# Decoder layer on one core: the triangular solve in staggered blocks of 32 rows, and the first phase's normalised rows made by GpSimd

## The chip, the core and the metric

The kernel runs on one core of one Trainium2 chip. TensorE (PE), VectorE (DVE), ScalarE (ACT), GpSimd (POOL) and SyncE (SP) each work through their own list of instructions in order and meet at semaphores. SP issues nearly all DMAs. The metric is the device time in microseconds of one execution.

## The reference, cut to what matters

Four sequences of 1024 tokens of width 256 go through a layer: a gated delta rule with short and long convolutions, cross attention on 64 context rows with 16 heads, and a mixture of 8 routed experts (2 per token) and shared ones. The part that the change touches is the chunkwise delta rule. For one head, with unit keys k and scaled keys kb:

```python
A = jnp.where(strict_lo, kb @ jnp.swapaxes(k, -1, -2), 0.0)
Tinv = jax.scipy.linalg.solve_triangular(eye + A, jnp.broadcast_to(eye, A.shape), lower=True, unit_diagonal=True)
u = Tinv @ v
w = Tinv @ kb
...
u_i = u_i - w_i @ S
o_i = q_i @ S + attn @ u_i
S = S + jnp.swapaxes(k_i, -1, -2) @ u_i
```

q, k and v come from layer-normalised rows, `(x - m) / sqrt(v + eps)`, by three projections, a causal convolution of 4 taps and SiLU.

## The kernel before, in words

**Groups and tiles.** The 4096 tokens are 8 groups (NG) of 512; a group is 4 tiles (T, index t) of 128 tokens, and each tile has 4 heads (H). The kernel makes chunks of 128 rows out of the reference's 32-row chunks, so the inverse that it needs is that of a 128x128 unit lower triangular matrix for each tile and head.

**First phase (before about 190 us).** For each group i the rows are normalised, turned on PE (`hidden_rows`, `transpose_rows`, L410), projected six times (`project`, L427, j = 0 to 5), drained by ACT into `pre` with the first tap (L1005, L1012), convolved by DVE (`conv`, three `scalar_tensor_tensor` of 128x512 for each j, L1582) and put through SiLU by ACT (L1023). DVE makes the mean and variance (`hidden_stats`, L1546 and L1550), POOL the inverse square root (`norm_scale`, L1332 and L1333), DVE the rows (`hidden_rows`, L1556). In group i DVE's order is conv(i,0), the transposes of `spread(i-1)`, stats of group i+1, conv(i,1), rows of group i+1, conv(i,2) to conv(i,5), `halo(i+1)`. ACT may fill `pre` of the next group only after that halo. POOL also reverses the taps of the long filter by 61 small copies (L1347, L1350).

**SP's list in the first phase.** After the first loads SP waits for the reversed taps (`taps_reversed`), stores them (L2294), waits until they have landed, and issues 8 loads of taps for group 0 (L2302). Behind them stand the store of the turned rows (L2310), the load of the input rows of group 2 (L2249, `load_rows(i + G)`) and the stores of keys and values. Each later group repeats this from the 8 tap loads on.

**Bodies (about 237 to 1015 us).** `body(i, x, ahead)` runs the delta rule of group i with the cross attention of group i-1 (x) and prepares group i+1 (ahead). For the triangular inverse, POOL eliminates inside the 32x32 diagonal blocks (`front_steps`, L1452 and L1454, 62 dependent instructions), DVE and ACT spread the result (`front_compact` L1705, `front_blocks` L1084), and PE makes `NT`, the product that couples the blocks (`front_squares`, L667), and the first-phase rows `Y` (`front_product`, L676, drained by ACT). Then `solve(q)`, q = 1 to 3, takes `UW = Y - N UW` on all 128 rows: 16 matmuls of 128x128 (L697) and four DVE subtractions of 128x512 (L1958) a pass. Since N is strictly lower in blocks of 32 rows, three passes end it. The loops that follow multiply `UW` with keys and queries (`wa`, L730 and L731), and carry the state from tile to tile.

**What prepares the next group.** `front_values(i+1,t)` turns keys and values (L496, L498); `front_gram(i+1,t)` makes the Gram matrices (L508), which DVE masks (L1672, L1675); POOL copies their diagonal blocks (L1436), DVE broadcasts them (`front_units`, L1682), and then POOL's 62 steps run.

**Order.** All of it is written out by hand: nothing plans it.

## Time and profile before

| what | value |
|---|---|
| median of 3 runs | 1253.77 us (1248.85 to 1254.12) |
| the profiled execution's own time | 1255.41 us |
| its span | 1253.5 us |
| PE busy | 1082.3 us (86%) |
| DVE busy | 869.6 us (69%) |
| POOL busy | 561.2 us (45%) |
| ACT busy | 528.7 us (42%) |
| mean granted TensorE clock | 0.951 |

From the profile's page, the busy share in 40 slices of 31.3 us each:

```profile
PE   4988888788799899899899999999989888977793
DVE  4888885863676876866876776777788465545477
ACT  4767763504223513522532532432441245734561
POOL 4234334246126636645734833843750233343452
PEclk9988988889899999999999999999999888998997
DMA  6544442340101421230150160130110442323488
```

A digit 9 means busy for 90% or more of the slice. Matmuls are pipelined, so a busy PE is not PE at its peak, and idle time of an engine that nothing waits for costs nothing. The profiled execution is 1.6 us above the median of the runs.

### The profile page before, as it was taken

How to read it: one execution, taken by the hardware profiler on the slowest of the kernel's cores; microseconds unless marked ns; L12 is line 12 of the kernel's file. 1: busy time of each engine (PE TensorE's matmuls, PEld its weight loads, DVE VectorE, ACT ScalarE, POOL GpSimd, SP SyncE). 2: the span in 40 equal slices, each digit the busy share in tenths (PEclk: the TensorE clock that was granted, in tenths of full speed). 3: DMA queues.
4: the chain of work that ended last, by engine and by line, in shares of the span. 5: the costliest groups of instructions: out<-in, count | busy, mean ns of one | idle time of the engine just before them, and what ended most of it. 6: DMA issues, size and time to landing. Idle time of an engine off the chain costs nothing.

```text
span 1253.5 us, 24153 instructions
## 1 busy us (share of the span) xinstructions
PE 1082.3 (86%) x8466; PEld 830.5 (66%) x8466; DVE 869.6 (69%) x2268; ACT 528.7 (42%) x968; POOL 561.2 (45%) x998
## 2 busy tenths in 40 slices
PE   4988888788799899899899999999989888977793
PEld 1645567676677676686686687676677666766682
DVE  4888885863676876866876776777788465545477
ACT  4767763504223513522532532432441245734561
POOL 4234334246126636645734833843750233343452
PEclk9988988889899999999999999999999888998997
DMA  6544442340101421230150160130110442323488
GB/s 167 167 133 144 133 140 74 136 144 18 68 1 44 132 85 34 98 123 9 72 180 1 60 195 1 60 124 1 52 68 10 153 169 83 98 77 106 125 262 321
DMA packets 86789, 127.56 MB, mean 102 GB/s; under 512 B 28304, under 2 KB 62608, under 8 KB 84496
## 3 DMA queue, kind: packets, MB, share of 16 engines
q1 hardware_dynamic: 79472, 106.30, 26.9%
q0 software_dynamic: 7200, 19.74, 4.4%
q8 instruction: 69, 1.13, 0.4%
q14 instruction: 48, 0.39, 0.1%
HBM read 66.47 MB, written 59.55 MB: 101 GB/s over the span
## 4 chain that ended last, share of the span: by engine, by line
PE 42%; POOL 15%; DVE 8%; issue 6%; ACT 5%; another core or an unknown queue 3%; DMA 0%; ACTq 0%; SPq 0%; DVEq 0%; POOLq 0%
PE bank L697 7%; POOL arena L1452 6%; POOL arena L1454 6%; PE bank L508 2%; ACT arena L1084 2%; PE bank L667 2%; PE bank L763 2%; PE bank L548 2%; PE bank L753 2%; PE bank L915 2%; PE bank L562 2%; PE bank L676 2%; POOL orn L1469 2%; PE bank L574 2%
## 5 line engine op out<-in xcount | busy, mean ns | idle before, releaser
L989 ACT ACTIVATE arena<-bank 128x512 f32<-128x512 f32 (+2 forms) x358 | 186.7, 540 | 451.1 <-PE bank L574 121.9
L1516 POOL DMA_INDIRECT results<-arena x78 | 76.4, 979 | 106.2 <-DVE arena L2139 77.5
L1582 DVE SCALAR_TENSOR_TENSOR arena<-arena,param 128x512 f32<-128x512 f32 x144 | 106.3, 751 | 23.7 <-ACT arena L1012 20.2
L1452 POOL TENSOR_TENSOR arena<-arena 128x126 f32<-128x126 f32 (+22 forms) x217 | 91.2, 420 | 37.7 <-DVE arena L1682 22.2
L697 PEld LDWEIGHTS bank<-arena 128*128 128x128 f32 x768 | 92.9, 200 | 5.3 <-issue 4.3
L1454 POOL TENSOR_TENSOR arena<-arena 128x126 f32<-128x126 f32 (+22 forms) x217 | 87.2, 402 | 17.0
L1436 POOL COPY arena<-arena 32x128 f32<-32x128 f32 x128 | 51.7, 404 | 95.4 <-DVE arena L1672 89.5
L697 PE MATMUL bank<-arena 128*128 128x128 f32 x768 | 93.8, 283 | 0.0
L915 PE MATMUL bank<-arena 128*128 128x128 f32 x624 | 87.3, 286 | 0.0
L1388 POOL DMA_INDIRECT slots_x<-arena x64 | 63.1, 987 | 49.1 <-DVE arena L1878 31.9
L915 PEld LDWEIGHTS bank<-arena 128*128 128x128 f32 x624 | 80.0, 201 | 1.1 <-issue 1.0
L410 PE MATMUL bank<-const,arena 128*128 128x128 f32 x256 | 40.4, 309 | 45.0 <-DVE arena L1556 38.5
L1958 DVE TENSOR_TENSOR arena<-arena,bank 128x512 f32<-128x512 f32 x96 | 61.9, 682 | 24.5 <-PE bank L697 18.9
L2128 DVE TENSOR_TENSOR arena<-bank,arena 128x128 f32<-128x128 f32 x78 | 22.4, 288 | 69.5 <-remote 23.9
L922 PE MATMUL bank<-arena 128*128 x156 | 51.6, 414 | 21.6 <-DVE arena L2128 20.4
L410 PEld LDWEIGHTS bank<-const,arena 128*128 128x128 f32 x256 | 32.3, 157 | 55.8 <-DVE arena L1556 31.8
L1412 POOL TENSOR_TENSOR arena<-arena,rb 128x256 f32<-128x256 f32 x32 | 19.8, 619 | 109.6 <-ACT arena L989 109.6
L1672 DVE SCALAR_TENSOR_TENSOR arena<-bank,sc,const 128x128 f32<-128x128 f32 x128 | 38.6, 342 | 37.3 <-PE bank L508 37.3
L1768 DVE TENSOR_REDUCE top<-bank 128x8 f32<-128x512 f32 x64 | 43.8, 685 | 29.5 <-PE bank L565 22.4
L634 PE MATMUL bank<-arena 128*128 128x512 f32 x128 | 56.5, 593 | 0.0
L667 PE MATMUL bank<-arena 128*128 128x128 f32 x256 | 35.0, 302 | 20.3 <-ACT arena L1084 13.6
L427 PE MATMUL bank<-hsT,wt 128*128 128x512 f32 x96 | 51.0, 683 | 0.8 <-ACT hsT L989 0.8
(273 smaller groups left out, 2683.2 us busy)
## 6 DMA issues: line engine op xcount, KB each, us to landing
arena<-slots_x SPq DMA_DIRECT2D x78, 129.0 KB
slots_x<-rows_of_no_token SPq DMA_DIRECT2D x8, 1161.0 KB
xt<-x_in SPq DMA_DIRECT2D x16, 512.0 KB, 4.9
kq_T<-kq SPq DMA_DIRECT2D x8, 1024.0 KB, 3.8
kq<-kq_T SPq DMA_DIRECT2D x8, 1024.0 KB
arena<-results SPq DMA_DIRECT2D x32, 256.0 KB
arena<-ffn_in SPq DMA_DIRECT2D x7, 768.0 KB, 4.2
vT<-v_T SPq DMA_DIRECT2D x8, 514.0 KB
```

The source lines that it names most:

```text
L410: last = tr(o[:, t * P:(t + 1) * P], src[:, t, c * P:(c + 1) * P], ident)
L634: last = mm(o[:, :], w_[:, c, :], xnT[:, c, :], start=c == 0, stop=c == CK - 1)
L667: last = mm(o[:, (h % H) * P:(h % H + 1) * P], A[:, h, :], Tf[:, h, :], start=True, stop=True)
L697: last = mm(oo, NT[:, h, :], (Y if q == 1 else UW)[:, h, :], start=True, stop=True)
L915: last = mm(o[:, s_ * P:(s_ + 1) * P], gu_w[:, n % 2, s_, c, :], xTs[:, n % 2, c, :], start=c == 0, stop=c == CK - 1)
L989: free(act.activation(out_, in_, func, **kw), name)
L1388: pool.indirect_dma_start(slots_x[PART[i]][:, :], bass.IndirectOffsetOnAxis(ap=slot_at[:, i * T + t, k:k + 1], axis=0), xn_f[:, t, :], Non ...
L1452: own.link(pool.tensor_tensor(tmp, rows32[:, m0:, k].unsqueeze(2).broadcast_to([P, nm, k]), units[:, 0:k, k].unsqueeze(1).broadcast_to([P, ...
L1454: ins = pool.tensor_tensor(rows32[:, m0:, 0:k], rows32[:, m0:, 0:k], tmp, ALU.subtract)
L1516: pool.indirect_dma_start(results[:, :], bass.IndirectOffsetOnAxis(ap=dest[:, n % YS:n % YS + 1], axis=0), ys[:, n % YS, :], None).then_in ...
L1582: ins = V.scalar_tensor_tensor(cv[:, k % 4, :], pre[:, j, d:d + GT], param[:, at + d:at + d + 1], cv[:, k % 4, :], ALU.mult, ALU.add)
L1958: free(V.tensor_tensor(UW[:, tt, :], Y[:, tt, :], o[:, :].rearrange("p (h c) -> p h c", h=H), ALU.subtract), n)
```

## The change

There are three parts.

**The solve.** Pass q now makes only rows 32q to 32q+31 of a tile. The twelve pairs (t, q) are taken in six steps, along diagonals: step s has all pairs with t + q = s + 1, so that a step never needs a row made in it. A matmul's stationary operand is the 32 columns of `NT` for block q, so it writes the 32 rows of block q in the tile's bank; the pairs of a step stand next to each other, in different column blocks of the PE array. ACT drains the first product straight into `UW`, and DVE subtracts in place, 32x512 at a time. `Y` is no longer read by the passes. Around the steps the cross attention, the turned keys and the effects (`wa`) are put in another order, in the first body too. ACT's wait for the long filter moves ahead of its first product, since `UW` lies where the filter's sums lie.

**First phase.** POOL makes the normalised rows, four `tensor_scalar` of 128x256 behind its inverse square root. DVE's statistics of group i+1 move ahead of conv(i,0), from group 1 on.

**SP.** Keys and queries of group i+2 are loaded in round i behind the late weights, where those of group i+1 were loaded at the head of the round.

```diff
+DIAGONALS = tuple(tuple((t, s + 1 - t) for t in reversed(range(T)) if 1 <= s + 1 - t < NQ) for s in range(T + NQ - 2))
...
-                def solve(q):
-                    for t in range(T):
-                        n = f"solve{t}{q}.{i}"
-                        o = open_bank(pe, n, t)
-                        for h in range(t * H, t * H + H):
-                            oo = o[:, (h % H) * P:(h % H + 1) * P]
-                            last = mm(oo, NT[:, h, :], (Y if q == 1 else UW)[:, h, :], start=True, stop=True)
-                        full(last, n)
+                def solve(s):
+                    mine = DIAGONALS[s]
+                    for t, q in mine:
+                        open_bank(pe, f"solve{t}{q}.{i}", t)
+                    for h in range(H):
+                        for t, q in mine:
+                            qq = slice(QB * q, QB * q + QB)
+                            last = mm(banks[t][qq, h * P:(h + 1) * P], NT[:, t * H + h, qq], UW[:, t * H + h, :],
+                                      start=True, stop=True)
+                            if h == H - 1:
+                                full(last, f"solve{t}{q}.{i}")
...
-                        drained(dve, f"solve{t}0.{i}")
-                        tt = slice(t * H, (t + 1) * H)
-                        free(V.tensor_tensor(UW[:, tt, :], Y[:, tt, :], o[:, :].rearrange("p (h c) -> p h c", h=H),
-                                             ALU.subtract), n)
+                        if q == 1:
+                            drained(dve, f"solve{t}0.{i}")
+                        rr, tt = slice(QB * q, QB * q + QB), slice(t * H, (t + 1) * H)
+                        free(V.tensor_tensor(UW[rr, tt, :], UW[rr, tt, :],
+                                             o[rr, :].rearrange("p (h c) -> p h c", h=H), ALU.subtract), n)
...
-            norm_scale(0, "hs", 1)
+            def hidden_rows(i):
+                pool.wait_ge(sem("hs_stats_ready"), i + 1)
+                own.link(pool.tensor_tensor(rstd[0][:, :], mv[0][:, :, 1], eps[:, 0, 0:T], ALU.add))
+                own.link(pool.tensor_tensor(rstd[0][:, :], rstd[0][:, :], minus_half[:, 0:T], ALU.pow))
+                if i:
+                    drained(pool, f"hsT0.{i - 1}")
+                    drained(pool, f"hsT1.{i - 1}")
+                for t in range(T):
+                    done(pool.tensor_scalar(xn_hs[:, t, :], xt[:, i % G, t, :], mv[0][:, t, 0:1], rstd[0][:, t:t + 1],
+                                            ALU.subtract, ALU.mult), "hs_rows_ready")
+
+            hidden_rows(0)
+            hidden_rows(1)
             reverse = prm("fir_l").rearrange("p (c j) -> p c j", c=CK)
...
             for i in range(NG):
+                if 0 < i < NG - 1:
+                    hidden_stats(i + 1)
                 conv(i, 0)
                 if i == 0:
                     weights_scaled()
+                    hidden_stats(1)
...
-                if i + 1 < NG:
-                    hidden_stats(i + 1)
-                conv(i, 1)
-                if i + 1 < NG:
-                    hidden_rows(i + 1)
-                for j in range(2, 6):
+                for j in range(1, 6):
                     conv(i, j)
...
                 if i + 1 < NG:
-                    if i:
-                        load_kq(i + 1)
                     load_v(i + 1)
                 if i:
                     load_late(i - 1)
+                if i + 2 < NG:
+                    load_kq(i + 2)
```

The order of the instructions shows three places. The first is POOL at the start of the first phase, before and then after: L1347 and L1350 (L1380 and L1383) are the copies that reverse the taps.

```order
L1332 TENSOR_TENSOR rstd_hs<-mv_hs,eps 128x4 [waits hs_stats_ready,tables_loaded,setup_pool]
L1333 TENSOR_TENSOR rstd_hs<-rstd_hs,minus_half 128x4 [waits pool_step]
L1347 COPY route<-param 128x2 x31
L1350 COPY route<-param 128x2 x30
L1332 TENSOR_TENSOR rstd_hs<-mv_hs,eps 128x4 [waits hs_stats_ready]
```

```order
L1368 TENSOR_TENSOR rstd_hs<-rstd_hs,minus_half 128x4 [waits pool_step]
L1373 TENSOR_SCALAR arena<-xt,mv_hs,rstd_hs 128x256 [waits pool_step]
L1373 TENSOR_SCALAR arena<-xt,mv_hs,rstd_hs 128x256 x3
L1367 TENSOR_TENSOR rstd_hs<-mv_hs,eps 128x4 [waits hs_stats_ready]
L1368 TENSOR_TENSOR rstd_hs<-rstd_hs,minus_half 128x4 [waits pool_step]
L1373 TENSOR_SCALAR arena<-xt,mv_hs,rstd_hs 128x256 [waits bank1_drained,bank0_drained,pool_step]
L1373 TENSOR_SCALAR arena<-xt,mv_hs,rstd_hs 128x256 x3
L1380 COPY route<-param 128x2 x31
L1383 COPY route<-param 128x2 x30
```

The copies stood behind the first inverse square root; they now stand behind the rows of groups 0 and 1, and so behind DVE's statistics of group 1. SP's list in this stretch keeps its order.

The second place is PE in a steady body, before and then after, from the projections' queries to the first effects: L697 (L699) is the solve, L548 (L549) the queries, L562 and L565 (L563 and L566) the masked scores, L574 the turned scores, L496 and L498 (L497 and L499) the turned keys and values.

```order
L697 MATMUL bank<-arena 128x128 x16
L548 MATMUL bank<-arena,wt 128x512 x4
L697 MATMUL bank<-arena 128x128 x16
L562 MATMUL bank<-arena 128x256 x4
L565 MATMUL bank<-mb,ident_b 128x512 x2
L697 MATMUL bank<-arena 128x128 x16
L574 MATMUL bank<-const,arena 128x128 x8
```

```order
L699 MATMUL bank<-arena 32x128 x4
L549 MATMUL bank<-arena,wt 128x512 x2
L699 MATMUL bank<-arena 32x128 x8
L549 MATMUL bank<-arena,wt 128x512 x2
L699 MATMUL bank<-arena 32x128 x12
L563 MATMUL bank<-arena 128x256 x4
L566 MATMUL bank<-mb,ident_b 128x512 x2
L699 MATMUL bank<-arena 32x128 x12
L497 MATMUL bank<-const,kq 128x128 x2
L499 MATMUL bank<-const,vT 128x128 x2
L699 MATMUL bank<-arena 32x128 x8
```

The number of solve matmuls stays 48 in a body; they stand in six lots, and the sixth (x4) follows behind the effects of tile 0 and the next turned keys.

The third place is DVE in a steady body after the change: L1985 is the subtraction, L1768 the queries, L1794 and L1798 the scores, L1991 and L1995 the effects.

```order
L1985 TENSOR_TENSOR arena<-arena,bank 32x512 [waits bank3_drained,bank3_filled]
L1985 TENSOR_TENSOR arena<-arena,bank 32x512 [waits bank2_filled]
L1985 TENSOR_TENSOR arena<-arena,bank 32x512 [waits bank1_filled]
L1794 TENSOR_REDUCE top<-bank 128x8 [waits bank4_filled]
L1798 TENSOR_TENSOR arena<-bank,top 128x512 [waits top_ready]
L1985 TENSOR_TENSOR arena<-arena,bank 32x512 [waits bank3_filled]
L1985 TENSOR_TENSOR arena<-arena,bank 32x512 [waits bank2_filled]
L1991 TENSOR_TENSOR kq<-kq,bank 128x2x128 [waits bank0_filled]
```

Twelve subtractions stand in a body as before, of 32 rows each, and the scores of tile 0 are split around the last ones.

## Rows read from the trace of the kernel before

**Rows 1.** Stretches: us, busy us (instructions) PE, PEld, DVE, ACT, POOL, clock, DMA, GB/s.

```profile
61.44:82.30 20.86, 16.96 (x69) 10.49 (x68) 18.21 (x34) 14.64 (x26) 7.89 (x4) 0.84 0.42 119
...
523.65:622.00 98.35, 92.47 (x736) 70.93 (x737) 72.57 (x180) 35.01 (x62) 53.48 (x105) 1.00 0.24 77
```

**Rows 2.** Chain that ended last, body 3: start us, us, engine and line.

```profile
524.77 3.84 PE bank L667 x32
...
535.96 3.57 PE bank L697 x32
539.53 3.44 PE bank L548 x8
...
557.84 0.57 PE bank L589 x16
558.41 0.44 PE bank L593 x16
...
565.94 1.06 PE bank L508 x8
...
583.54 1.25 DVE arena L1682
...
620.04 0.72 DVE arena L1705
```

**Rows 3.** PE's timeline, body 3: the idle time stands in brackets.

```profile
553.41 1.13 PE L562 MATMUL bank<-arena 64*128 64x256 f32 x8 [0.83 <-ACT arena L989]
```

**Rows 4.** DVE's timeline, body 3.

```profile
545.02 2.48 DVE L1958 TENSOR_TENSOR arena<-arena,bank 128x512 f32<-128x512 f32 x4 [1.27 <-PE bank L697]
```

**Rows 5.** DVE's timeline, first phase, groups 1 and 2.

```profile
42.72 2.33 DVE L1582 SCALAR_TENSOR_TENSOR arena<-arena,param 128x512 f32<-128x512 f32 x3 [1.73 <-ACT arena L1012]
...
63.30 2.33 DVE L1582 SCALAR_TENSOR_TENSOR arena<-arena,param 128x512 f32<-128x512 f32 x3 [1.79 <-ACT arena L1012]
...
67.43 1.42 DVE L1546 BATCH_NORM_STATS2 stats_hs<-xt 128x6 f32<-128x256 f32 x4
...
71.69 1.38 DVE L1556 TENSOR_SCALAR arena<-xt,mv_hs,rstd_hs 128x256 f32<-128x256 f32 x4 [0.21 <-POOL rstd_hs L1333]
```

**Rows 6.** PE's timeline, first phase, group 2.

```profile
73.13 1.97 PE L410 MATMUL bank<-const,arena 128*128 128x128 f32 x8 [3.90 <-DVE arena L1556]
```

**Rows 7.** POOL's timeline, first phase.

```profile
11.61 4.20 POOL L1347 COPY route<-param 128x2 f32<-128x2 f32 x31
15.70 3.75 POOL L1350 COPY route<-param 128x2 f32<-128x2 f32 x30
...
28.53 1.54 POOL L1333 TENSOR_TENSOR rstd_hs<-rstd_hs,minus_half 128x4 f32<-128x4 f32 x1
48.69 0.61 POOL L1332 TENSOR_TENSOR rstd_hs<-mv_hs,eps 128x4 f32<-128x4 f32 x1 [18.61 <-DVE mv_hs L1550]
```

**Rows 8.** The timeline of SP's DMA issues, first phase.

```profile
21.97 0.61 SPq L2294 DMA_DIRECT2D taps<-route  x1
29.05 6.16 SPq L2302 DMA_DIRECT2D arena<-taps  x8
...
36.01 0.43 SPq L2249 DMA_DIRECT2D xt<-x_in  x1
```

**Rows 9.** DMA issues by line: count, KB each, median us to landing.

```profile
xt<-x_in SPq DMA_DIRECT2D x16, 512.0 KB, 4.9
```

**Rows 10.** Timelines around 218 us, where POOL and DVE both read SBUF.

```profile
215.74 0.38 DVE L1693 TENSOR_TENSOR arena<-arena 128x126 f32<-128x126 f32 x1
...
218.03 0.66 POOL L1415 TENSOR_TENSOR arena<-arena,sc 128x256 f32<-128x256 f32 x1
...
218.26 0.67 DVE L1693 TENSOR_TENSOR arena<-arena 128x126 f32<-128x126 f32 x1
```

**Rows 11.** First body: POOL's first step for group 1, PE's next squares.

```profile
273.53 0.26 POOL L1452 TENSOR_TENSOR arena<-arena 128x31 f32<-128x31 f32 x1 [1.78 <-DVE arena L1682]
...
309.63 5.89 PE L667 MATMUL bank<-arena 128*128 128x128 f32 x32 [5.05 <-ACT arena L1084]
```

More of the change, by code:

```diff
@@ L733, in body @@
                     full(last, n)
-                    if x and t == 1:
-                        values(0)
-                        turned_scores(1)
-                    if x and t == 2:
-                        values_turned(0)
-                    if x and t == 3:
-                        values(1)
-                        masked_scores(2)
-                        values_turned(1)
-                        if ahead:
-                            front_gram(i + 1, 0)
+                if x:
+                    context()
+                    rows()
+                    solve(0)
+                    queries(0)
+                    solve(1)
+                    queries(1)
+                    solve(2)
+                    masked_scores(0)
+                    solve(3)
+                    if ahead:
+                        front_values(i + 1, 0)
+                    solve(4)
+                    effects(0)
+                    if ahead:
+                        front_values(i + 1, 1)
+                    solve(5)
+                    effects(1)
+                    turned_scores(0)
+                    masked_scores(1)
+                    if ahead:
+                        front_values(i + 1, 2)
+                    effects(2)
+                    values(0)
+                    turned_scores(1)
+                    if ahead:
+                        front_values(i + 1, 3)
+                    values_turned(0)
+                    effects(3)
+                    values(1)
+                    masked_scores(2)
+                    values_turned(1)
+                    if ahead:
+                        front_gram(i + 1, 0)
+                else:
+                    keys_loaded(1)
+                    for t in range(T):
+                        front_gram(1, t)
+                        solve(t)
+                    effects(0)
+                    solve(4)
+                    effects(1)
+                    solve(5)
+                    front_values(1, 0)
+                    front_values(1, 1)
+                    effects(2)
+                    front_values(1, 2)
+                    effects(3)
+                    front_values(1, 3)
                 def gate_hidden(m, k):
@@ L950, in _ @@
             steps(1)
-            queries()
+            queries(0, 1)
             steps(1)
@@ L1735, in anykey, with queries @@
                     free(V.tensor_scalar(abc, o[:, :], 1.0, XD ** -0.5, ALU.min, ALU.mult), n)
-                def queries():
+                def queries(*ms):
                     drained(dve, f"any.{i}")
-                    for m in range(CK):
+                    for m in ms:
                         n = f"qx{m}.{i}"
@@ L1760, in context, with scores @@
                     done(last, "kblk_ready")
-                def scores(t):
-                    for c in range(CK):
+                def scores(t, banks_=(0, 1)):
+                    for c in banks_:
                         n = f"sx{t}{c}.{i}"
@@ L1990, in body @@
                     free(last, n)
-                    if x and t == 2:
-                        values(0)
+                if x:
+                    solve(0)
+                    queries(0)
+                    solve(1)
+                    queries(1)
+                    solve(2)
+                    solve(3)
+                    scores(0, (0,))
+                    solve(4)
+                    effects(0)
+                    scores(0, (1,))
+                    solve(5)
+                    effects(1)
+                    scores(1)
+                    effects(2)
+                    values(0)
+                    effects(3)
+                else:
+                    filled(dve, f"N{T - 1}.{i}")
+                    for t in range(T):
+                        front_gram(1, t)
+                        solve(t)
+                    effects(0)
+                    solve(4)
+                    effects(1)
+                    solve(5)
+                    front_units(1)
+                    for t in range(2, T):
+                        effects(t)
                 if x:
```

84 lines of the change are left out of this document (21 added, 63 removed).

## The prediction

> **What bounds the kernel now.** I read three views in this order. The table of stretches says which engine is full: in a steady body of 98.35 us PE is busy 92.47 us, DVE 72.57 and POOL 53.48, at full clock; in a first-phase group of 20.86 us DVE is busy 18.21 and PE 16.96 at a mean clock of 0.84 [rows 1]. The chain of waits says how the body closes on itself [rows 2]: from the squares at 524.77 it runs on PE without a gap past the first Gram matrix of the next group (565.94), then DVE broadcasts the units at 583.54, POOL's 62 steps fill 585 to 620, DVE hands back at 620.04 and ACT's blocks release the next squares. So a body is 59 us of PE work, 36 us of POOL and 5 us of hand-over, and a microsecond saved on PE ahead of the units shortens the body by one, as long as PE isn't waiting for something else by then. In the first phase DVE's timeline shows the period [rows 5]: between two groups it sits idle 1.79 us for ACT's first tap, and it makes the rows (1.38 us, after 0.21 idle) that PE has waited 3.90 us for [rows 6].
>
> The sum is made against the profiled execution, 1255.41 us, which lies 1.6 us above the median of the runs; that is taken off at the end.
>
> **Steady bodies (groups 1 to 6).** Removed: three passes of 3.57 us on PE [rows 2], 10.7 us, and the 0.83 us that PE waited behind the third [rows 3]. Added: six steps. A step is four matmuls deep however many pairs stand in it, if pairs in different column blocks run side by side. That they do is seen at the attention values, which are such matmuls of 128 rows by 32 columns: 16 records take 0.44 us, 0.028 each [rows 2], against 3.57/32 = 0.112 for full ones. Four matmuls one behind the other in one column block I take at the full price, 8 x 0.112 = 0.9 us, so 5.4 us. There is a cost at each change of shape: the first batch of narrow matmuls took 0.57 us where the next took 0.44 [rows 2], 0.13 us. A solve step is entered and left, so 12 x 0.13 = 1.6 us. PE's work falls by 10.7 - 5.4 - 1.6 = 3.7 us.
>
> The Trainium skill (TensorEngine Tiling, section Tiling Modes) says that changing the tiling mode drains TensorE, while a change of tile alone does not. The 0.13 us above is this trace's sign of it. Without that rule the saving would be 5.3 us; with it, 3.7.
>
> The dependences cost something back. DVE does four subtractions in 2.48 us, 0.62 each, and I keep that for 32 rows, since the length along the free dimension is the same 512 [rows 4]. I laid the new order out by hand from 535.96, counted from the squares as 11.2. DVE's timeline has it busy with the attention mask until 12.5, so the first subtraction ends at 13.2. The queries, 0.86 us a matmul pair, 1.7 a half [rows 2], cover steps 0 and 1. Step 4 waits 0.9 us for the second subtraction of step 3, because only 0.45 us of turned keys stand between. Step 5 waits 0.5, since DVE puts two score operations over the same 512 elements, some 1.4 us, ahead of step 4's subtractions. The turned scores of tile 0 wait 0.4 for the other half of the scores, and the next masked scores 0.7 for ACT's exponentials. That is 2.5 us of waits for 0.83 before. The first Gram matrix moves from 41.2 to 39.2: 2.0 us earlier. Behind it the order is the old one and all shifts. Without the shape changes it would be 3.5; if the waits come out twice as long, -0.5. I take 2.2 a body, nearer to the laid-out figure, 13 us in six bodies, range -3 to 21. In the last body nothing of a next group fills the gaps: 1 us, range -2 to 3.
>
> The earlier load of keys and queries hides nothing now: the turned keys stood at 555 with no wait. It takes 1 MB away from the queue in front of the values, which the new order wants 10 us sooner. I cost it at nothing.
>
> **First body.** POOL's steps start at 273.53 and the next squares at 309.63 [rows 11]. In the new order DVE's four maskings and twelve subtractions follow each other closely and the units come at about 269.5, 3 us sooner. ACT's first products wait for the last turn of the long filter, at 247.6, not 244.5; DVE's short filter covers that. Gain 3 us, range 0 to 6.
>
> **First phase, each group.** DVE loses the rows, 1.38 + 0.21, and the statistics (1.42, and some 0.4 of aggregation behind) slide into the 1.79 us of idle time [rows 5]: 20.86 falls to about 17.5. PE is busy 16.96 of that [rows 1] and no longer waits the 3.90 [rows 6], so it just fits. But POOL's work isn't free to DVE. While POOL ran a 128x256 operation of 0.66 us, DVE's 128x126 took 0.67 us and not 0.38 [rows 10]; and POOL's addition of four elements took 0.61 us and ended with DVE's first convolution step [rows 7]. So I charge four rows of 0.3 to 0.45 us to DVE, 1.2 to 1.8. The period becomes about 18.8 us, between 17.8 and 19.6: 2.05 us for each of groups 1 to 6, 12.3 us in all (7.5 to 18).
>
> The Trainium skill (SBUF - State Buffer, section Who interferes with whom) says that a DVE instruction with two SBUF inputs and a GpSimd instruction that reads SBUF exclude each other for the whole instruction. The convolution is of that kind. It speaks against this move: with the rule the period is 18.8 to 19.6, without it 17.8. The rows agree with the rule in the case shown.
>
> **First phase, the start.** This is the part that I think decides. The 61 copies of the taps ran at 11.6 to 19.4, when POOL had nothing else [rows 7]. Now they come behind the rows of group 1, whose inverse root ended at 30.1 [rows 7]. Rows of 4 x 0.45 (if free) to 4 x 1.2 (if each waits for a convolution step) end at 32 to 35; the copies need 8 us more when free, and each that meets a convolution may wait up to 0.75 for it: reversed at 43 to 49, where it was 19.5. SP waits there. Then come the store (0.6 to issue, 7.1 until it had landed in a crowded queue; I take 3 to 7), 6.16 us of tap loads and the store of group 0's rows, and only then the input rows of group 2, issued at 36.01 before [rows 8] and now at 53 to 63, landing 4.9 later [rows 9]. DVE needs them for the statistics at the head of group 1, with every convolution of that group behind. Before, conv(1,0) began at 42.72 [rows 5]; now at the landing plus 1.8: 60 to 70. I take 64.8, a loss of 22 us, range 16 to 28.
>
> **Sum.** 1255.4 + 22 - 12.3 - 3 - 13.2 - 1 = 1247.9, less 1.6 = 1246.3.
>
> **Rivals.**
> 1. *The stall at the start costs more than all gives.* Place: DVE's wait for the rows of group 2; price: 28 us if each copy and each row waits for a convolution step and the tap store takes its 7 us; the same exclusion leaves only 7.5 us in the later groups. With half the gain of the bodies (7): 1253.8 + 28 - 7.5 - 3 - 7 = 1264. With these gains it decides once the stall passes 24 us. For it: the 0.61 us addition [rows 7]. Against: during the stall DVE is idle, so the remaining copies run at full speed; the loss limits itself. 17%.
> 2. *The steps' waits take back what the narrow matmuls save.* Bodies give 0.5 us each, the rest as forecast: 1253.8 + 9.7 - 3 - 3 = 1257, no change. For it: PE's saving of 3.7 us rests on two differences of tenths, and DVE has 12 subtractions and 4 scores between steps 0 and 5. 18%.
> 3. *Nearly all of it is gained.* Bodies give 3.5 us, the first body 6, the last 3, groups 3 us each, and the stall is 17: 1253.8 + 17 - 18 - 21 - 6 - 3 = 1223. For it: PE really is the bound from 524.77 on, and DVE has 26 us of idle time a body. 17%.
> 4. *The pairs don't run side by side.* Then a body has 10.7 us of solve as before plus 1.6 of shape changes and the waits, 3.3 us more in each of seven: 1253.8 + 9.7 - 3 + 23 = 1283. The attention rows [rows 2] speak against it. 2%.
>
> The forecast has 46%, with an own range of 1236 to 1256.
>
> **Numbers.** About 0.5%, 6 us, is what can be told from no change, so faster means below 1247.5. The forecast puts 0.28 there, 0.16 at no change and 0.02 above; rival 3 adds 0.17 to faster; rival 2 gives 0.04, 0.10 and 0.04; rival 1 gives 0.04 to no change and 0.13 to slower, rival 4 its 0.02. Faster 0.49, no change 0.30, slower 0.21. Range 1226 to 1263.
>
> **What will show it.** In the first phase: the last reversing copy near 47 and an idle stretch of DVE of some 20 us before group 1's statistics; period then 18 to 19.6, PE waiting under 1 us for its rows, and convolution steps that meet POOL longer than 0.75. In a body: solve steps of 0.9 us with gaps of 0.5 to 1 before steps 4 and 5, subtractions still of 0.62 to 0.69 us, and 96 to 98 us from squares to squares against 98 to 100. I'm wrong if the stall is under 10 us, if the body's period hasn't moved, or if turned keys wait for a load.

## The result, and the profile after

| what | before | after |
|---|---|---|
| median of 10 runs each on one chip | 1253.57 us (1248.85 to 1256.7) | 1266.13 us (1261.91 to 1268.89) |
| the profiled execution's own time | 1255.41 us | 1270.85 us |
| its span | 1253.5 us | 1268.7 us |
| PE busy | 1082.3 us | 1048.2 us |
| DVE busy | 869.6 us | 868.7 us |
| POOL busy | 561.2 us | 613.1 us |
| mean granted TensorE clock | 0.951 | 0.943 |

The changed kernel is slower: the ratio is 1.010 with a 95% interval of 1.008 to 1.0119, some 12.6 us. Forecast were 1246.3 us, with a range of 1226 to 1263, and the time lies above both. Two executions of one variant below (e8) were slower than its fastest by more than 1.5%; its median and ratio leave them out. PE lost 34 us of work, and none of it shows in the time.

From the page of the changed kernel, the busy shares in 40 slices of 31.7 us each, and from its groups the lines that matter (busy us and mean ns of one, then idle time before them):

```profile
PE   3569997778699889889989889989988888977892
DVE  3389985882676866877777777767687464555477
POOL 3577762438216645734833843752751223344452
PEclk9779998989799999999999999998999889998996
...
L411 PE MATMUL bank<-const,arena 128*128 128x128 f32 x256 | 38.1, 296 | 61.0 <-POOL arena L1373 47.8
...
L1985 DVE TENSOR_TENSOR arena<-arena,bank 32x512 f32<-32x512 f32 x96 | 65.9, 686 | 27.5 <-PE bank L699 12.5
...
L699 PE MATMUL bank<-arena 128*32 128x128 f32 x768 | 55.2, 285 | 22.5 <-DVE arena L1985 20.6
```

DVE's second slice holds a 3 where it held an 8 before: that is the start of the first phase. The 768 records of the solve's matmuls (two for each matmul, 48 matmuls in each of 8 bodies) are busy for 55.2 us (93.8 before, all with no idle time ahead of them), but PE now stands idle 22.5 us in front of them, 20.6 of these for the subtractions.

The first squares of a body on PE (L668, before L667) cut the execution into pieces that can be compared one by one. Lengths in us, from one such start to the next:

| piece | before | after | difference |
|---|---|---|---|
| start to body 0 | 237.47 | 249.95 | +12.5 |
| body 0 | 72.16 | 70.47 | -1.7 |
| body 1 | 116.94 | 116.31 | -0.6 |
| body 2 | 98.20 | 99.35 | +1.2 |
| body 3 | 100.42 | 100.71 | +0.3 |
| body 4 | 98.19 | 99.37 | +1.2 |
| body 5 | 100.39 | 100.74 | +0.4 |
| body 6 | 98.18 | 100.42 | +2.2 |
| body 7 and the experts | 331.55 | 331.38 | -0.2 |

**The first phase.** POOL's timeline after (start us, us, then line and operation) answers to [rows 7]. Four rows take 4.84 us when DVE is idle, 1.21 each, and 6.63 beside the convolution. The copies come behind the second four, and the second batch of copies meets DVE's work: 5.41 us for 30, where 3.75 were enough.

```profile
11.13 4.84 POOL L1373 TENSOR_SCALAR arena<-xt,mv_hs,rstd_hs 128x256 f32<-128x256 f32 x4
...
33.12 6.63 POOL L1373 TENSOR_SCALAR arena<-xt,mv_hs,rstd_hs 128x256 f32<-128x256 f32 x4
39.70 4.32 POOL L1380 COPY route<-param 128x2 f32<-128x2 f32 x31
43.89 5.41 POOL L1383 COPY route<-param 128x2 f32<-128x2 f32 x30
```

SP's DMA issues after, answering to [rows 8]: the store of the taps at 49.32, the input rows of group 2 at 59.03, where it was 36.01.

```profile
49.32 0.39 SPq L2330 DMA_DIRECT2D taps<-route  x1
51.21 6.75 SPq L2338 DMA_DIRECT2D arena<-taps  x8
58.08 0.90 SPq L2346 DMA_DIRECT2D hs_T<-hsT  x1
59.03 0.43 SPq L2285 DMA_DIRECT2D xt<-x_in  x1
```

DVE's timeline after, answering to [rows 5]. DVE sits idle for 16.57 us ahead of the statistics of group 2, and conv(1,0) starts at 66.55, 23.8 us later than before. The next groups begin at 85.98 and 105.15.

```profile
64.81 1.41 DVE L1579 BATCH_NORM_STATS2 stats_hs<-xt 128x6 f32<-128x256 f32 x4 [16.57 <-DMA xt<-x_in]
66.55 2.29 DVE L1611 SCALAR_TENSOR_TENSOR arena<-arena,param 128x512 f32<-128x512 f32 x3
...
81.72 2.33 DVE L1611 SCALAR_TENSOR_TENSOR arena<-arena,param 128x512 f32<-128x512 f32 x3 [1.61 <-ACT arena L1032]
...
85.98 2.33 DVE L1611 SCALAR_TENSOR_TENSOR arena<-arena,param 128x512 f32<-128x512 f32 x3
...
105.15 2.33 DVE L1611 SCALAR_TENSOR_TENSOR arena<-arena,param 128x512 f32<-128x512 f32 x3
```

From conv(1,0) to conv(7,0) it takes 113.6 us in six groups, 18.9 each, where it took 124.8, 20.8 each. So 11.2 of the 23.8 us come back.

**A steady body.** PE's timeline of body 3 after (the squares began at 536.08). The six steps of L699 take 1.06 or 1.07 us each, whether they hold 8, 16 or 24 records (4, 8 or 12 matmuls): the pairs do run side by side. But PE waits: 0.49 for the queries, 1.67 before step 3, 0.95 before step 4, 0.28 before step 5, 0.70 in the turned scores, 0.78 before the masked ones.

```profile
547.19 1.06 PE L699 MATMUL bank<-arena 128*32 128x128 f32 x8
548.74 1.96 PE L549 MATMUL bank<-arena,wt 128*128 128x512 f32 x4 [0.49 <-issue]
550.62 1.07 PE L699 MATMUL bank<-arena 128*32 128x128 f32 x16
...
553.53 1.07 PE L699 MATMUL bank<-arena 128*32 128x128 f32 x24
554.58 1.13 PE L563 MATMUL bank<-arena 64*128 64x256 f32 x8
...
557.91 1.07 PE L699 MATMUL bank<-arena 128*32 128x128 f32 x24 [1.67 <-DVE arena L1985]
...
560.53 1.07 PE L699 MATMUL bank<-arena 128*32 128x128 f32 x16 [0.95 <-DVE arena L1985]
...
563.32 1.06 PE L699 MATMUL bank<-arena 128*32 128x128 f32 x8 [0.28 <-DVE arena L1985]
...
566.54 0.63 PE L575 MATMUL bank<-const,arena 128*128 128x128 f32 x4 [0.70 <-DVE arena L1798]
567.94 1.13 PE L563 MATMUL bank<-arena 64*128 64x256 f32 x8 [0.78 <-ACT arena L1009]
```

DVE's timeline of the same stretch. Step 2 of PE ended at 554.60, DVE was free from 554.47, and its subtraction began at 556.37. The wait of 1.90 us is put down to nothing that is seen ("remote"). Step 3 ended at 558.98, and there DVE began at once.

```profile
553.72 0.75 DVE L1768 SCALAR_TENSOR_TENSOR arena<-bank,param,arena 128x512 f32<-128x512 f32 x1 [0.35 <-PE bank L549]
556.37 2.12 DVE L1985 TENSOR_TENSOR arena<-arena,bank 32x512 f32<-32x512 f32 x3 [1.90 <-remote]
558.98 2.12 DVE L1985 TENSOR_TENSOR arena<-arena,bank 32x512 f32<-32x512 f32 x3 [0.49 <-PE bank L699]
```

The chain of waits of the same microseconds has this time on the path that ended last:

```profile
553.72 0.06 DVE arena L1768
553.78 2.56 another core or an unknown queue
```

What came late is PE's signal. The trace also records when each semaphore was updated. PE's last matmuls of step 2 ended at 554.60 (ends of matmuls are modelled) and its next ones began at 554.58, but its three increments for step 2 stand at 556.35, 556.39 and 556.43, and DVE began at 556.37.

The late start stands in every body from 2 to 7, and in none before. What body 1 lacks is the scatter: from body 2 on POOL issues eight indirect DMAs there, each 0.96 us, the last one from 554.07 to 555.03 in body 3. In all six bodies DVE's subtraction began 1.34 to 1.67 us behind the end of the last. In bodies 2, 4 and 6 the subtraction of step 1 was late too, by 1.60, 1.31 and 0.61 us; in body 1 by 0.03.

A count over the whole trace points there too. Take every idle time over 0.15 us that another engine's increment ended, and call it near when it reaches into the time from 0.3 us before to 2 us behind an indirect DMA. Of the 156 near waits for PE, 40 were ended by an increment that came over 0.3 us behind its matmul; of the 363 others none, and of the 58 near waits for DVE or ACT none. In all 14 traces together it is 624 of 2256, none of 5119 and none of 787. That is where the experiments had to look.

POOL's timeline of body 3, the last of the eight, and DVE's of body 1, step 2:

```profile
554.07 0.96 POOL L1421 DMA_INDIRECT slots_x<-arena  x1 [0.30 <-issue]
```

```profile
356.12 2.12 DVE L1985 TENSOR_TENSOR arena<-arena,bank 32x512 f32<-32x512 f32 x3 [0.17 <-PE bank L699]
```

### The profile page after: what moved, and what is told of

It is laid out like the page before. It is cut to its first block, busy times and chain, and to the rows that moved or that the text cites. A ratio compares the mean times of both kernels' runs of the same rounds, so it can differ in the third digit from the quotient of the medians.

```text
span 1268.7 us, 24141 instructions
## 1 busy us (share of the span) xinstructions
PE 1048.2 (83%) x8466; PEld 778.8 (61%) x8466; DVE 868.7 (68%) x2236; ACT 529.1 (42%) x968; POOL 613.1 (48%) x1030
## 4 chain that ended last, share of the span: by engine, by line
PE 43%; POOL 22%; DVE 12%; issue 9%; ACT 6%; another core or an unknown queue 4%; DMA 2%; SPq 1%; ACTq 0%; DVEq 0%; POOLq 0%
POOL arena L1485 7%; POOL arena L1487 7%; PE bank L428 3%; PE bank L509 3%; PE bank L668 3%; DVE arena L1985 3%; PE bank L549 3%; PE bank L935 2%; PE bank L477 2%; ACT arena L1104 2%; POOL arena L1373 2%; PE bank L677 2%; PE bank L783 2%; PE bank L699 2%
## 5 line engine op out<-in xcount | busy, mean ns | idle before, releaser
L1611 DVE SCALAR_TENSOR_TENSOR arena<-arena,param 128x512 f32<-128x512 f32 x144 | 109.7, 773 | 30.1 <-ACT arena L1032 26.4
L935 PE MATMUL bank<-arena 128*128 128x128 f32 x624 | 87.3, 285 | 0.2 <-ACT arena L1282 0.2
L1985 DVE TENSOR_TENSOR arena<-arena,bank 32x512 f32<-32x512 f32 x96 | 65.9, 686 | 27.5 <-PE bank L699 12.5
L935 PEld LDWEIGHTS bank<-arena 128*128 128x128 f32 x624 | 80.1, 201 | 1.2 <-issue 1.0
L1445 POOL TENSOR_TENSOR arena<-arena,rb 128x256 f32<-128x256 f32 x32 | 19.8, 619 | 111.8 <-ACT arena L1009 111.8
L699 PE MATMUL bank<-arena 128*32 128x128 f32 x768 | 55.2, 285 | 22.5 <-DVE arena L1985 20.6
L2164 DVE TENSOR_TENSOR arena<-bank,arena 128x128 f32<-128x128 f32 x78 | 22.5, 288 | 67.6 <-issue 21.9
L699 PEld LDWEIGHTS bank<-arena 128*32 128x32 f32 x768 | 41.5, 113 | 43.9 <-issue 28.3
L1794 DVE TENSOR_REDUCE top<-bank 128x8 f32<-128x512 f32 x64 | 44.0, 687 | 26.9 <-PE bank L566 19.4
L668 PE MATMUL bank<-arena 128*128 128x128 f32 x256 | 35.9, 307 | 24.5 <-ACT arena L1104 17.7
L668 PEld LDWEIGHTS bank<-arena 128*128 128x128 f32 x256 | 34.4, 220 | 27.4 <-ACT arena L1104 20.4
```

The lines of the kernel that those rows point to most:

```text
L668: last = mm(o[:, (h % H) * P:(h % H + 1) * P], A[:, h, :], Tf[:, h, :], start=True, stop=True)
L699: last = mm(banks[t][qq, h * P:(h + 1) * P], NT[:, t * H + h, qq], UW[:, t * H + h, :], start=True, stop=True)
L935: last = mm(o[:, s_ * P:(s_ + 1) * P], gu_w[:, n % 2, s_, c, :], xTs[:, n % 2, c, :], start=c == 0, stop=c == CK - 1)
L1611: ins = V.scalar_tensor_tensor(cv[:, k % 4, :], pre[:, j, d:d + GT], param[:, at + d:at + d + 1], cv[:, k % 4, :], ALU.mult, ALU.add)
L1985: free(V.tensor_tensor(UW[rr, tt, :], UW[rr, tt, :], o[rr, :].rearrange("p (h c) -> p h c", h=H), ALU.subtract), n)
```

## The experiments

Ratios are against the kernel before on the same chip, whose median was 1254.0 to 1254.6 us in all of them.

| run | what | median us | ratio, 95% |
|---|---|---|---|
| e1_solve_only | new solve alone | 1254.7 | 0.998 to 1.003 |
| e2_first_phase_only | new first phase alone | 1267.7 | 1.007 to 1.014 |
| e3_copies_ahead | after, copies moved back | 1253.9 | 0.998 to 1.002 |
| e4_scatter_split | after, indirect DMAs later | 1256.3 | 1.000 to 1.003 |
| e5_before_split | before, indirect DMAs later | 1260.2 | 1.002 to 1.006 |
| e6_rows_both | after, rows 0 and 1 by DVE | 1238.9 | 0.987 to 0.990 |
| e7_rows_both_split | e6 and e4 together | 1231.1 | 0.978 to 0.984 |
| e8_and_order | e7, other order of a body | 1238.2 | 0.984 to 0.990 |
| e9_solve_only_split | e1, indirect DMAs later | 1244.7 | 0.991 to 0.996 |
| e10_gpsimd_busy | e4 and 32 copies | 1260.9 | 1.002 to 1.007 |
| e11_plain_dmas | e4 and 8 plain DMAs | 1255.7 | 1.000 to 1.004 |
| e12_twenty_plain | e4 and 20 plain DMAs | 1260.9 | 1.004 to 1.007 |

**e1 and e2, the change in halves.** e1 takes the changed kernel and puts the first phase and SP's loads back to what they were; e2 takes the kernel before and makes only the first phase new.

> The kernel before with the solve in six steps and the new order of the bodies, but its own first phase and its own order of the loads of keys and queries. Theory T (read from the two traces): the bodies give nothing, since PE now waits some 5 us a body for DVE's subtractions and for ScalarE's and DVE's turned scores; summed over the squares' starts, body 0 gains 1.7, body 1 0.6, and bodies 2 to 6 lose some 5: 1256.5 us, between 1252 and 1259. The prediction's own sum for this part: 3 + 13.2 + 1 less, 1236.5 us. Rival R: the bodies do gain their 17 us and what takes them back is the later load of keys and queries: also 1236 to 1240 us here.

> The kernel before with the new first phase alone (rows by GpSimd, statistics ahead of the first convolution, the tap-reversing copies behind the rows of group 1). Theory T: it carries nearly the whole difference, +12.4 us at the start of the first squares and nothing after: 1264 to 1267 us. If the loss came from the bodies or from an interplay of both parts, it would be under 1260 us.

Both came out as theory T has it. The first phase alone costs 13 us, the solve alone is worth nothing. R falls, since e1 has the old loads. Bodies 2 to 6 of e1 take 99.18, 100.74, 99.02, 100.70 and 99.03 us. Bodies 2 to 5 are those of the changed kernel; body 6 took 100.42 there, for a reason that stands in the section on the prediction.

**e3, the stall.**

```diff
             hidden_rows(0)
-            hidden_rows(1)
             reverse = prm("fir_l").rearrange("p (c j) -> p c j", c=CK)
...
                 last.then_inc(sem("taps_reversed"), 1)
+            hidden_rows(1)
```

> The changed kernel with GpSimd's 61 tap-reversing copies moved back between the rows of group 0 and the rows of group 1, nothing else. Theory S (the stall): SP waits for the reversed taps before it loads the rows of group 2, and DVE waited 16.6 us for these; with the copies done by about 27 us that wait goes, conv(1,0) starts at about 50 us instead of 66.6, and the time is 1266 - 16.6 = 1249.5 us (1247 to 1253). Rival: GpSimd's rows at 1.2 us each, not the load, are what holds the first phase, or DVE then waits as long for the first tap of ScalarE: 1260 us or more.

The time fell by 12.3 us, not by 16.6: the stall is most of the loss, and something was left under it. SP now issues the rows of group 2 at 37.88, and DVE's wait for them is gone. DVE's timeline of this run shows what comes in its place:

```profile
48.37 2.33 DVE L1611 SCALAR_TENSOR_TENSOR arena<-arena,param 128x512 f32<-128x512 f32 x3 [7.18 <-ACT arena L1032]
...
52.63 2.33 DVE L1611 SCALAR_TENSOR_TENSOR arena<-arena,param 128x512 f32<-128x512 f32 x3
```

Conv(0,5) waits 7.18 us. On PE the turning of group 1's rows stands ahead of the sixth projection of group 0, and POOL makes these rows in 7.80 us, from 34.47 to 42.27; PE waited 10.65 us for them. That is the cost of a row on POOL at the one place where nothing is ahead of it, and it was hidden below the stall.

**e6, the rows of groups 0 and 1 by DVE.** POOL keeps the rows of groups 2 to 7, the copies stand where they stood before.

```diff
             hidden_stats(0)
             halo(0)
+            hidden_rows(0)
...
                     weights_scaled()
                     hidden_stats(1)
+                    conv(0, 1)
+                    hidden_rows(1)
```

> The changed kernel with the first phase mixed: groups 0 and 1 have their rows from DVE (as before: statistics of group 1 behind the first convolution's weights, rows behind conv(0,1)), with the copies of the taps at their old place, groups 2 to 7 have them from GpSimd. Theory: in the run with the copies ahead conv(1,0) still began at 52.6 us against 42.7 before, 3.7 us from the rows of group 0 (4.84 us by GpSimd for 1.38 by DVE) and the rest from the rows of group 1 (7.8 us, with project(0,5) queued behind them on PE); both go, and the steady groups keep their 1.9 us each: 1253.9 - 9.9 = 1244 us (1241 to 1247). Rival: the load of the rows of group 2 or ScalarE's first tap is then waited for at the same place: 1250 us or more.

1238.9 us, better than expected. Conv(1,0) starts at 44.13 (42.72 before), and DVE's timeline has the next two groups at 62.55 and 81.45:

```profile
62.55 2.33 DVE L1620 SCALAR_TENSOR_TENSOR arena<-arena,param 128x512 f32<-128x512 f32 x3
...
81.45 2.33 DVE L1620 SCALAR_TENSOR_TENSOR arena<-arena,param 128x512 f32<-128x512 f32 x3
```

The first squares come at 225.7, 11.8 us before those of the kernel before: the move of the rows is a gain as soon as the first two groups are left out of it.

**e4 and e5, the indirect DMAs moved.** Of the eight of a body four now stand between the rows of tiles 1 and 2, four behind those of tile 3.

```diff
+                    if t == 2 and i >= 3:
+                        scatter(i - 3, (0, 1))
                     drained(pool, f"kv{t}.{i}")
...
-                if i >= 2:
-                    scatter(i - 2)
...
                     front_rows(i + 1)
                     if i >= 2:
+                        scatter(i - 2, (2, 3))
```

> The changed kernel with GpSimd's 8 indirect DMAs of a body (the scatter of group i-2's rows) issued later: four between the rows of tiles 1 and 2, four behind the rows of tile 3. In bodies 2 to 7 DVE's subtraction of step 2 began 1.5 to 2.2 us later than TensorE's step 2 ended, in body 1, which has no scatter, 0.17 us. Theory A: the indirect DMAs hold DVE up; moved, step 2's subtraction follows at once, PE's wait before step 3 falls from 1.7 to about 0.1 in six bodies, and the time is 1266 - 9 = 1257 us (1254 to 1260), unless the same hold falls on another waited instruction. Rival B: the delay comes from something else (a fetch of instructions, the 64-row matmuls that follow the step): same place, same delay, 1266 us within 3.

Theory A, within a microsecond: 1256.3 us. In DVE's timeline of body 3 the subtraction of step 2 begins at 549.01, where PE's step ended at 548.98, and bodies 2 to 6 take 96.45, 99.05, 96.61, 99.07 and 96.32 us, 13.1 less in sum than the changed kernel. The late signals are not all of that: 1.4 us is a stretch at a lower clock in body 6 of the changed kernel, which e3 (99.03 there, with the same late signal) doesn't have.

```profile
549.01 2.12 DVE L1986 TENSOR_TENSOR arena<-arena,bank 32x512 f32<-32x512 f32 x3 [0.16 <-PE bank L699]
```

> The kernel before with the same two-part placing of GpSimd's indirect DMAs as in the run above that moved them, nothing else. In the kernel before PE waits only 0.83 us in this stretch, and the late starts of DVE under the indirect DMAs (up to 1.8 us) stand in front of nothing that PE waits for. Theory A1: the delay costs only where PE waits for DVE a step later, so here nothing is gained: 1254.6 us within 2. Rival A2: the indirect DMAs cost this body as much as the changed one: 1245 us. In the first case the new solve's own gain is the difference to the changed kernel with moved DMAs, some 1.6 us a body.

The kernel before doesn't gain, it loses 5.7 us. Its bodies 2 to 6 are 1.3 to 1.6 us longer each. In their new place the four DMAs at 558.44 to 563.33 meet something that its own order waits for. PE's timeline of this run, and ACT's: ACT was free at 560.45 and the bank that it drains was full at 561.5, yet it starts at 564.10, and PE waits too.

```profile
563.70 0.69 PE L589 MATMUL bank<-arena,Va 128*32 128x128 f32 x16 [1.34 <-issue]
```

```profile
564.10 0.60 ACT L989 ACTIVATE arena<-bank 128x512 f32<-128x512 f32 x1 [3.66 <-remote]
```

So the delay is not DVE's alone: ACT suffers it as well, PE's increment standing at 564.08 here, 2.59 us behind its matmul. It costs what stands behind the waiting instruction. The kernel before had it under passes that wait for nothing: the 1.27 us in [rows 4] is one of these late starts, 1.28 us behind the last indirect DMA, and PE's next pass began only 3.1 us later.

**e9, the solve alone, with the DMAs moved.**

> The kernel before with the new solve and order of the bodies (as in the first run) and with the indirect DMAs in two parts. Theory A: 1254.7 - 10 = 1245 us (1242 to 1248). Against the kernel before with the DMAs in two parts (1260.2) that would be 15 us for the new solve, close to the prediction's 17.2; against the kernel before as it was (1254.6) it is the 10 us that the new solve is worth once nothing holds its steps. Rival: the gain of moving the DMAs came with the new first phase or the new order of loads: 1252 us or more.

1244.7 us. Between e1 and e9, which differ in the place of the indirect DMAs alone, the five bodies fall from 498.7 to 487.2 us. It also shows that the order of SP's loads is worth nothing: with the old one bodies 2 to 6 take 96.45, 99.02, 96.30, 99.07 and 96.33 us, the same as in e4.

**e7 and e8.** e7 joins e6 and e4. In e8 the turned keys of tile 2 and its effects moved into PE's last two waits:

```diff
                     effects(1)
-                    turned_scores(0)
-                    masked_scores(1)
                     if ahead:
                         front_values(i + 1, 2)
+                    turned_scores(0)
                     effects(2)
+                    masked_scores(1)
```

> The mixed first phase together with the indirect DMAs in two parts. If both gains are of different places they add: 1253.9 - 9.9 - 9.8 = 1234 us (1230 to 1238). If they draw on the same slack: 1240 us or more.

> As the run before it, and in the bodies the turned keys and values of tile 2 stand ahead of the first turned scores, and the effects of tile 2 (on PE and DVE) between the turned scores and the next masked scores, where PE waited 0.70 and 0.78 us a body. Theory: both waits are covered, 1.4 us in six bodies and 0.8 in the last: 1234 - 9 = 1225 us (1222 to 1230). Rival: everything behind (the values of tile 0, whose probabilities come from ScalarE) is late by the same, or DVE's scores are: 1234 us within 2.

e7 is the fastest of all, 1231.1 us: 1.9% (1.6 to 2.2%) below the kernel before and 35 us below the changed one. Its five bodies take 487.0 us, those of e6 498.9: a third such pair.

e8 didn't bring the 9 us. Its times spread from 1234.6 to 1248.1, and even the fastest is behind e7's slowest (1233.0). DVE's effects of tile 2 stood ahead of its scores of tile 1 there too. Its trace, of an execution of 1256.1 us, has body 4 at full clock in 97.7 us, 96.2 in e7: PE's wait of 0.78 is gone and that of 0.70 is 0.26, but two new ones for DVE's scores of tile 1 take 1.17 and 0.69 us. In bodies 2, 3, 5 and 6 the granted clock was half for 3.4 us besides, which e7's trace doesn't have. How much of the loss in the other executions is the waits' and how much the clock's is left open.

**e10 to e12, what it is about the indirect DMAs.** All three are e4 with something else in the place that the DMAs left; it writes to memory that nobody reads.

```diff
+                if i >= 2:
+                    pool.wait_ge(sem("slots_ready"), i - 1)
+                    for _ in range(32):
+                        own.link(pool.tensor_copy(side[:, :], pad_row_[:, 0:192]))
```

> The changed kernel with the indirect DMAs in two later parts, and in their old place 32 copies of 128x192 by GpSimd, one after the other, from a constant tile to a tile that nobody reads (some 10 us, as long as the eight DMAs took). It tells what it is about the indirect DMAs that holds the others up. If GpSimd's mere work, or its port to the memory, did it, DVE's subtraction of step 2 is late again and the time is 1266 us; if it is the DMAs, the time stays at 1256.3 us within 3.

```diff
+                    for k in range(8):
+                        pool.dma_start(side_d[k, :, :], pad_row_[:, :]).then_inc(sem("side_stored"), 16)
```

> The changed kernel with the indirect DMAs in two later parts, and in their old place eight plain DMAs of 128 rows of 1032 bytes from GpSimd's queue, of a constant tile to memory that nobody reads: the traffic of the old place without the indirection. If the traffic or the issue from GpSimd's queue holds the others up, step 2's subtraction is late again and the time is 1262 to 1266 us; if it needs the indirect form (GpSimd writing the list of addresses), 1256.3 us within 3.

> As the run with eight plain DMAs, but with twenty. The eight were issued in 4.45 us and so ended before steps 1 and 2 of the solve; twenty take some 11 us, from 540.7 to 552 in body 3, and lie over both steps, as the indirect ones did in the changed kernel. If traffic or issue from GpSimd's queue holds DVE up, the subtraction of step 2 starts 1.5 to 2 us late and squares come 99.3 and 100.7 us apart in bodies 2 and 3; if it needs the indirect form, 96.4 and 99.0 us apart, and the subtraction 0.2 us behind TensorE.

Bodies 2 to 6 sum to 487.4 us in e10, 487.1 in e11 and 487.4 in e12, against 487.5 in e4 and 500.6 in the changed kernel. Neither a busy POOL nor plain DMAs from its queue hold anything up. In e11 the eight issues were over at 545.1, ahead of steps 1 and 2, so e12 was needed: there they ran from 538.95 to 549.80, and the subtraction of step 2 at 548.73 waited 0.16 us.

e10 and e12 were still 4.6 us slower than e4, which no theory had. The pieces show where: all of it lies behind the squares of body 7 (338.9 and 336.7 us, for 333.0). There the eight indirect DMAs are still issued in one go, and the work put ahead of them pushes them to a later place: in e12 onto steps 3 and 4 of the solve, in e10 behind them, onto the signals of the effects and of the turned scores. This part is less sure than the bodies: without any added work the same piece took from 329.7 (e6) to 335.0 us (e1), and e11, which has late signals there too, took 333.0. DVE's and PE's timelines of e10:

```profile
954.25 0.42 DVE L1997 TENSOR_TENSOR kq<-kq,bank 128x256 f32<-128x256 f32 x1 [3.18 <-remote]
```

```profile
956.90 2.08 PE L564 MATMUL bank<-arena 64*128 64x256 f32 x8 [5.79 <-ACT arena L1010]
```

e12 has both kinds in one body. POOL's timeline, with plain DMAs up to 940.6 and the last indirect one at 949.95:

```profile
929.79 10.85 POOL L1512 DMA_DIRECT2D side_d<-rows_of_no_token  x20 [4.73 <-DVE arena L1911]
940.95 1.05 POOL L1422 DMA_INDIRECT slots_x<-arena  x1 [0.30 <-issue]
...
949.95 0.96 POOL L1422 DMA_INDIRECT slots_x<-arena  x1 [0.30 <-issue]
```

DVE's timeline, twice held, and PE's, which waits for it:

```profile
948.08 1.41 DVE L1992 TENSOR_TENSOR arena<-arena,bank 32x512 f32<-32x512 f32 x2 [1.50 <-remote]
952.41 0.42 DVE L1998 TENSOR_TENSOR kq<-kq,bank 128x256 f32<-128x256 f32 x1 [2.92 <-remote]
```

```profile
944.55 1.90 PE L700 MATMUL bank<-arena 128*32 128x128 f32 x16 [2.28 <-DVE arena L1992]
```

The effect came back where the indirect form came back. How the indirect form delays PE's signals is open. The instruction held is not one that POOL's reads of SBUF would lock out in the way of [rows 10]: POOL's 32 copies in e10 delayed nothing.

## Why the prediction was wrong

**The first phase: the mechanism and the place were right, the sizes nearly, one of them by luck.** The stall was named as what decides. The taps were reversed at 49.3 (43 to 49 foretold), the rows of group 2 were issued at 59.03 (53 to 63), conv(1,0) began at 66.55 (64.8): 23.8 us for 22. The groups gave 1.87 us each for 2.05, a period of 18.9 for 18.8. One term was mis-sized: a row of POOL was charged 0.45 us if free and took 1.21, and 1.45 to 1.95 in the later groups (means of four). It made rows(0) 3.5 us longer than DVE's, but that lay ahead of the stall, and conv(0,5)'s wait for group 1's rows lay beneath it. The term is small here and large in e3, where it kept 10 us.

The period is right by luck, for two of its terms were wrong and cancel. POOL's rows were to cost DVE 1.2 to 1.8 us a group, and DVE's wait for ACT's first tap was to vanish. In fact the 18 convolution steps of a group take 13.9 us together for 13.5, so that cost is 0.4; and the wait, 1.76 us on the mean of groups 1 to 6 before, is 0.87 (0 to 1.61) after. From the 17.5 us of the prediction, 0.9 and 0.4 lead to 18.8. The Trainium skill (SBUF — State Buffer, section Who interferes with whom) calls the port pair that DVE and GpSimd share an exclusive lock, and the prediction took it to exclude the two for the whole instruction. The trace doesn't bear that out for this pair, though the 18.9 fall in the range that was given for it: three convolution steps ran in 2.41 us (2.33 alone), two of them almost wholly beside one row of POOL, which took 1.78 us for 1.22. DVE's timeline and POOL's, around 91 us of the changed kernel:

```profile
90.84 2.41 DVE L1611 SCALAR_TENSOR_TENSOR arena<-arena,param 128x512 f32<-128x512 f32 x3
```

```profile
90.90 1.78 POOL L1373 TENSOR_SCALAR arena<-xt,mv_hs,rstd_hs 128x256 f32<-128x256 f32 x1
```

**The first body:** 3 us were foretold, 1.7 came.

**The steady bodies: this term failed.** 13.2 us less were foretold for bodies 1 to 6, 4.6 more came, 17.8 us apart. (The other terms are 2.9, 1.3 and 0.8 us apart; the profiled execution lay 4.7 us above its median, not 1.6, which leaves the 19.8 us between forecast and median.) Step by step:
- *Four matmuls deep whatever the width* held. A step took 1.07 us and not 0.9 + 0.26 for its two changes of shape: 6.4 a body for 7.0. PE's work fell as foretold, or a little more.
- *Subtractions of 0.62* took 0.70, since fewer of them stand in a row, as the 2.48 for four in [rows 4] includes an overlap. Over twelve that is 1 us of DVE.
- *Waits of 2.5 us* were 4.9 in body 3. The ones laid out by hand were right within tenths: 0.95 for 0.9 before step 4, 0.28 for 0.5 before step 5, 0.70 for 0.4 in the turned scores, 0.78 for 0.7 behind. Missing were 0.49 at the queries, which wait for DVE's mask operation, and 1.67 before step 3.
- That last wait is the step that failed: the layout had none before step 3, since it let DVE begin when PE's step ended. In the runs PE's signal came 1.75 us (body 3) to 2.50 us (body 6) after that, beside indirect DMAs. Such a wait stood in the trace of before, the 1.27 us at [rows 4]; the prediction took only the 2.48 from that row. Nothing waited for it there. In the new order 1.7 us of matmuls stand between step 2 and step 3, and the late signal takes that and more.

With the DMAs moved (e4), the five bodies 2 to 6 take 7.9 us less than before, 1.6 each: near the 2.2 of the sum. So of the 17.8 us the late signals are 11.5 to 11.9, as the pairs e1 and e9, e3 and e4, e6 and e7 give them for these bodies. In body 6 there was more: two steps ran at a lower clock, 0.66 granted between 858 and 868 with 1.00 around it, and took 1.92 and 1.64 us for 1.07. PE's wait of 1.86 us before it doesn't explain the dip by itself: in e3 PE waited 1.85 us at the same place and the clock stayed at 1.00. Why it fell is open.

**The sum** in the measured sizes: 1255.4 + 23.8 - 11.2 - 1.7 + 4.6 - 0.2 = 1270.7, and the profiled execution took 1270.85.

**The rivals.** Rival 2 is what happened, for a further reason than it named and worse than it was priced: it left the bodies 0.5 us each, and they lost 0.8. Its 1257, with the measured bodies, first phase and profile, becomes 1266. Rival 1 had the place right, and its stall was all but there (23.8, deciding from 24), but the later groups gave 11.2 us and not its 7.5. Rivals 3 and 4 fall: the pairs run side by side, the gain in the bodies isn't there.

**What would show it:** the copies (reversed at 49.3, for near 47), the idle time of DVE (16.6, for some 20) and the period (18.9) were near what was written, the last for the wrong reason; the 96 to 98 us from squares to squares were not, and that was the stated sign of being wrong.

## What to carry to other kernels

When a chain is cut into shorter steps, read what its engines wait for at that place, and compare each start with the end of what it waits for: a late start of 1 to 2 us that was hidden behind a long pass becomes the path once the pass is gone. Before work is moved in front of other work on an engine's list, follow every queue behind it to its first load, here copies, store, tap loads, input rows. The same move can be a gain from the third repetition on and a loss in the first two, and then it should be made from there on alone.

## What the runs showed of the hardware

While GpSimd issues indirect DMAs (0.96 us each, 1.27 apart), PE's semaphore increments can reach DVE and ACT late: 1.75 us behind the matmul in body 3 of the changed kernel, 2.50 in its body 6, 2.59 for ACT in e5. By our count it is 624 of 2256 waits for PE near an indirect DMA, none of 5119 elsewhere, and none of 787 waits for DVE's or ACT's increments near one. 32 copies of GpSimd or 20 plain DMAs in the same place don't do it: five bodies take 487.4 us then, and 498.7 to 500.6 with the indirect ones. The Trainium skill (SBUF — State Buffer, section Who interferes with whom) says that PE and ACT never wait on anyone; for the ports it speaks of no run here contradicts it, but ACT in e5 was held by a signal of PE, which is no port.

Solve steps of 128x32 stationary columns cost the same 1.07 us for one, two, three column blocks. A 128x256 subtract-and-multiply with two scalars per partition takes GpSimd 1.21 us and DVE 0.35 (1.38 for four). Beside DVE's `scalar_tensor_tensor` on SBUF it takes GpSimd 1.54 to 2.27, and the 18 steps of DVE in such a group take 13.9 us for 13.5.
